# A graph layer with experts: two finished blocks after every third chunk instead of one

### Which function is being tuned?

```python
x = x + gnn(layernorm(x), conv_w, attn_l, attn_r, h_bias, src, dst, etype)
#   feat = einsum('ni,rhid->rnhd'); e = leaky_relu(el + er) of each edge
#   alpha = softmax of e over the edges of one target
#   h = segment_sum(alpha * feat_src, dst) + h_bias
x = x + moe(layernorm(x), router_w, w1, b1, w2, b2)
#   probs = softmax(tokens @ router_w.T); top 2 of 8, renormalized
#   out = tokens + sum over e of combine[:, e] * (gelu(tokens @ w1[e] + b1[e]) @ w2[e] + b2[e])
```

### What does the change do?

On TensorE, ScalarE and VectorE the step after a chunk is written twice where b is 2. Each of the two compares `done` with the chunk's last block for itself. The last chunk has b = 0.

```diff
@@ TensorE, end of chunk @@
                         close_cell()
-                        windows(eng, done, now & 31, lambda w: window(w, w))
+                        for _ in range(1 + (b == 2)):
+                            windows(eng, done, now & 31, lambda w: window(w, w))
@@ VectorE, end of chunk @@
-                        windows(eng, done, info & 31, lambda w: window(w, w))
+                        for _ in range(1 + (b == 2)):
+                            windows(eng, done, info & 31, lambda w: window(w, w))
```

### Where does the old version spend its time?

How to read it: one execution, slowest core, us unless ns; L and a number is a source line. 1 busy time by engine, 2 the same in 40 slices (tenths; PEclk the granted TensorE clock), 3 DMA queues, 4 the chain that set the end, 5 groups by cost and what they waited for, 6 DMA issues and landing times.

```text
span 1331.3 us, 26785 instructions
## 1 busy us (share of the span) xinstructions
PE 1116.9 (84%) x5811; PEld 812.6 (61%) x5812; DVE 953.5 (72%) x2713; ACT 607.8 (46%) x1867; POOL 594.9 (45%) x613
## 2 busy tenths in 40 slices
PE   0676999999605588899888999999889899999998
PEld 0263444444203366777677777777777777888887
DVE  8984887888844477677677677777777777566664
ACT  0732333333103355554554555555555555655554
POOL 0240000000367777777777777777777730000000
PEclk9997999999756799899999999999999999999999
DMA  7127545555455334334333343333334460000000
GB/s 243 62 43 239 226 201 203 224 194 215 160 155 168 98 102 108 102 105 109 104 105 105 104 108 105 101 107 104 107 102 109 101 57 9 14 16 16 16 16 6
DMA packets 73488, 148.62 MB, mean 112 GB/s; under 512 B 24121, under 2 KB 47810, under 8 KB 69298
## 3 DMA queue, kind: packets, MB, share of 16 engines
q0 software_dynamic: 25664, 71.30, 20.9%
q1 hardware_dynamic: 33415, 41.65, 9.8%
q10 hardware_dynamic: 14315, 34.77, 6.6%
HBM read 107.46 MB, written 40.94 MB: 111 GB/s over the span
## 4 chain that ended last, share of the span: by engine, by line
PE 32%; DVE 17%; issue 13%; POOL 4%; ACT 2%; DVEq 2%; ACTq 0%; DMA 0%; POOLq 0%
PE psh L1050 14%; PE py L999 8%; PE ph L986 6%; POOL G_second L870 2%; POOL G_third L870 2%; DVE rq L1337 1%; DVE xo L1295 1%; DVE rs L1339 1%; DVE rq L1338 1%; DVE xn L1341 1%; PE psW L1020 1%; ACT G_first L1150 1%; DVE xo L1303 1%; DVE xr L1322 1%; DVE xr L1318 1%
## 5 line engine op out<-in xcount | busy, mean ns | idle before, releaser
L999 PE MATMUL py<-w2s,hT 128*128 128x256 f32 x992 | 261.2, 386 | 14.2 <-ACT hT L1118 14.1
L986 PE MATMUL ph<-hacc,w1s 128*128 (+1 forms) x1984 | 262.0, 278 | 0.0
L986 PEld LDWEIGHTS ph<-hacc,w1s 128*128 128x128 f32 x1984 | 246.6, 191 | 20.9 <-issue 10.3
L1118 ACT ACTIVATE hT<-ph,b1s 128x128 f32<-128x128 f32 x496 | 150.4, 359 | 197.8 <-PE ph L986 197.8
L603 PE MATMUL psf<-wsb,stg 128*128 128x512 f32 x480 | 215.7, 603 | 10.7 <-ACT stg L650 10.7
L1295 DVE SCALAR_TENSOR_TENSOR xo<-py,comb,xo 128x256 f32 (+1 forms) x248 | 119.8, 483 | 121.6 <-PE py L999 79.5
L870 POOL DMA_INDIRECT G_first<-node_rows,ir x168 | 178.1, 1060 | 49.1 <-issue 46.0
L870 POOL DMA_INDIRECT G_second<-node_rows,ir x168 | 176.9, 1053 | 49.3 <-issue 46.3
L870 POOL DMA_INDIRECT G_third<-node_rows,ir x168 | 176.3, 1049 | 49.1 <-issue 47.1
L999 PEld LDWEIGHTS py<-w2s,hT 128*128 128x128 f32 x992 | 169.3, 191 | 33.8 <-ACT hT L1118 19.4
L603 PEld LDWEIGHTS psf<-wsb,stg 128*128 128x128 f32 x480 | 89.9, 192 | 112.9 <-issue 101.6
(11 more groups left out here) (264 smaller groups left out, 1457.7 us busy)
## 6 DMA issues: line engine op xcount, KB each, us to landing
node_rows<-fsb ACTq DMA_DIRECT2D x30, 1040.0 KB, 4.6
dlb<-slot_targets SPq DMA_DIRECT2D x34, 512.0 KB, 3.8
residual_rows<-xt SPq DMA_DIRECT2D x1, 3840.0 KB
xin<-residual_rows SPq DMA_DIRECT2D x30, 128.0 KB, 3.1
xt<-in_x_dram SPq DMA_DIRECT2D x1, 3712.0 KB
out_dram<-xo SPq DMA_DIRECT2D x29, 128.0 KB
G_first<-node_rows,ir POOLq DMA_INDIRECT x192
G_second<-node_rows,ir POOLq DMA_INDIRECT x168
```

Source lines behind the costliest of these rows:

```text
L986: mm = eng.matmul(ph[e % 2][:, hh * P:(hh + 1) * P], w1s[:, k, e, hh * P:(hh + 1) * P], hacc[:, bass.ds(r, 1), k * P:(k + 1) * P] .rearran ...
L999: mm = eng.matmul(py[e % 2][:, 0:D], hT[:, e % 2, hh, :], w2s[:, hh, e, :], start=(hh == 0), stop=(hh == KD - 1))
L1118: eng.activation(hT[:, e % 2, hh, :], ph[e % 2][:, hh * P:(hh + 1) * P], ACT.Gelu, bias=b1s[:, e, hh:hh + 1]).then_inc(s_ge, 1)
```

### How fast was the old version?

| | |
|---|---|
| Time, median of three | 1338.31 us |
| Profiled execution, its own time | 1333.11 us |
| Its span | 1331.3 us |
| TensorE busy | 1116.9 us (84%) |
| VectorE busy | 953.5 us (72%) |
| ScalarE busy | 607.8 us (46%) |
| GpSimd busy | 594.9 us (45%) |
| A gather into `G_third` from the loop (168 of them) | 1049 ns mean, 49.1 us idle before them, 47.1 of it issue |
| Expert matmuls, up (1984) and down (992) | 262.0 and 261.2 us |
| Granted TensorE clock, mean | 0.951 |

### What happened to the run time?

The kernel now needs 0.85% more time.

The changed kernel took 1351.2 us in the median (1343.93 to 1357.43, 11 runs), the kernel before 1338.36 us beside it (1333.49 to 1341.77, 11 runs): ratio 1.0085, interval 1.0059 to 1.011. The profiled execution took 1352.78 us with a span of 1351.0 us, 19.7 us over the span before. Of the 11 runs five took 1343.93 to 1345.51 us and six 1351.2 to 1357.43 us; the profiled one is of the longer kind, so its intervals show more loss than the 12.8 us between the medians.

What follows compares the result with a forecast made beforehand. TensorE was taken to bound the kernel; about 117 us removed from the end against 116 to 122 us added in the loop gave -1 to +5 us, less 1 to 4 us: 1337 us expected, range 1322 to 1350.

Steps and rivals of the forecast that it cites:

- TensorE sets the pace, and gathers don't: Loop of chunks: TensorE busy 90.28 of 100 us; gathers about 2 us per chunk quicker than their users, one 12.7 us wait.
- the move itself is neutral: Up to seven blocks leave the closing loop, about 117 us, and add 116 to 122 us in the loop of chunks.
- The gain of 1 to 4 us: Loop of chunks: an estimated 1 to 4 us saved, as chunks now run with GpSimd partly idle.
- the fast one: Loop of chunks: seven blocks fill TensorE's idle tenth, up to 5 us each: 1303 us; faster by over 0.5% given 0.25.
- total work is the same, and both places run back to back on all engines: Loop of chunks and closing loop: moved blocks cost about the same in either, so the sum is -1 to +5 us.
- the way to slower: Loop turns: held gather buffer and new branch cost 2 to 3 us each, 20 in all: 1358 us; over 0.5% slower 0.17.

### Why the prediction missed

The prediction was 1337 us, no change, with a range of 1322 to 1350; it came out at 1351.2 us, 0.85% slower (1.0059 to 1.011), just outside.

**The main cause.** The step behind a chunk is written out once more in TensorE's loop over the chunks, whose body grew from about 1710 to about 1960 instructions. The loop no longer stays in the engine between its turns: the packets of its instruction queue (q8) rose from 15 to 70, nine for each of the six returns and one for the longer program, and TensorE stands 2.64 to 3.09 us at each return; behind the gap it runs at the half clock (granted 0.51 from 1031 to 1038 us), so that 12 matmuls take 5.56 us, not 2.9. With the second block in a short inner loop on TensorE, and nothing else changed, the kernel took 1338.02 us, ratio to the kernel before 0.9996 (0.9977 to 1.0014), with 15 packets and no gap. With the original order and only a copy of the code in TensorE's loop that is jumped over, it took 1355.29 us, ratio 1.0116 (1.0097 to 1.0135), with 70 packets and a gap at each return. With the same copy ahead of the loop, so that the program is as long but the loop is not, it took 1339.34 us, ratio 1.0017 (0.9994 to 1.0041), with 16 packets. With a shorter copy that is jumped over, of three experts instead of eight (a body of about 1820), it took 1358.35 us, ratio 1.0173 (1.0125 to 1.0221), again with 70 packets and the gaps.

The Trainium skill bears on both parts of this. Its page "Runtime: NRT & Kernel Launch", section "Instruction fetch mechanics", says that TensorE's instruction memory holds 128 KiB, 2048 instructions, is refilled in blocks of 16 KiB, and that a branch to code that isn't there must wait for a fetch. The packets agree with the block (each is of 16384 bytes) and the gap with the wait. The step, between about 1710 and 1820 instructions, looks lower than the stated size, but agrees with it when whole blocks are counted. An estimate from these figures: 128 KiB is eight blocks of 256 instructions, and counted off from the start of TensorE's listing the loop's body lies across eight of them in the kernel before, with the inner loop and with the copy ahead of the loop, and across nine in the three kernels with a gap, which fetch nine packets in every turn. The same section speaks of a window of only two blocks. The kernel before does not bear that out for TensorE: it returned six times over about 1710 instructions, and between 501.62 and 1134.34 us no packet moved. "TensorE: Matmul & The Clock Gate" in the Trainium skill, Part 1, says that the idle array falls to half its clock and returns with activity; the rows at 0.51 and then 1.00 agree.

**Right: TensorE sets the pace, and gathers don't.** GpSimd stood 98.9 us for a free buffer in the changed kernel, and VectorE waited for gathered rows no longer than before (12.8 us, once, against 12.7).

**Right: the move itself is neutral.** The prediction held that the chunks gain what the closing loop loses, 16.6 to 17.4 us per block. The kernel that makes the move without the longer TensorE loop took 1338.02 us, and the interval of its ratio runs from 0.23% below the kernel before to 0.14% above. In it the last expert matmuls ahead of the loop's sixth return start 99.1 us later than before (1131.22 against 1032.09 us), 16.5 us for each of six moved blocks. The gain of 1 to 4 us that was taken off for chunks with GpSimd partly idle was an estimate, and no run separates it from nothing. Of the two ways to another time, the fast one (the blocks fill TensorE's idle time, 1303 us) is refuted by the same run: in it too, a wait of 1.07 us for the logits and 0.42 us of issue still stand behind the doubled block.

**Wrong: "total work is the same, and both places run back to back on all engines", taken for the whole price.** The sum priced instructions that are executed, and put what more code in the loop costs at nothing, without a reason. The term that was missing is the return of the loop. In the profiled executions the excess there is 2.7 to 4.2 us at each of six returns, net of the wait for the logits that now hides under it; by the medians (1351.2 against 1338.02 us with the inner loop) the loss is 13.2 us, 2.2 us per return.

**Right in size, wrong in cause: the way to slower.** The prediction named one, 2 to 3 us per turn and 20 us in all, and put it down to a held gather buffer and the new branch on all engines. Neither was it: with the second block in an inner loop on TensorE GpSimd still stood 83.8 us for a buffer, and all three engines made the second comparison in every turn, and the time was that of the kernel before. That its price per turn was near the measured one is luck, as it belongs to another mechanism.

**What stays open.** The gap is 4.4 to 4.9 us where the copy is jumped over and 2.6 to 3.1 us where it is executed. The packets differ there too: two of them start within each gap where the copy is jumped over (518.26 and 518.36 us, with the first matmul at 522.71 us), and one where it is executed (536.43 us, with the first matmul at 539.26 us). That the jump over the last code leaves less time for what comes to be fetched ahead agrees with this and was not tested. That the step is the ninth block, and so depends on where the body begins as well as on its length, comes out of the counts of the packets and of the listing alone; no run moved the body of the loop by a few instructions to see it. Why the changed kernel's runs fall into two groups, 1344 to 1345.5 and 1351 to 1357 us, is not shown.

### What carries over to other kernels?

Before a part is written out once more in a runtime loop, count the loop's instructions per engine, also those that are only jumped over: on TensorE a body of about 1710 was free to return to, one of about 1820 cost 21.6 us in six returns, and ones of about 1960 cost 12.8 us (executed) and 16.9 us (jumped over). A gap with the releaser "issue" at the first instruction of a turn, with more packets in an instruction queue than the kernel had before, is its sign; an inner loop over the same code takes it away. And moving whole units of work from one TensorE-bound stage to another that is just as bound by it changed nothing here, although the loop's busy table shows a tenth of idle time: that idle time comes from a chain that each chunk keeps.

### What did the runs show of the hardware?

- Code that is never executed can cost time if it lies in TensorE's loop: 250 instructions that are jumped over made the kernel 16.9 us slower, and a copy of 114 made it 21.6 us slower (1358.35 against 1336.71); the same 250 ahead of the loop made no measurable difference, and neither did a like copy in ScalarE's loop (ratio 1.0022, 0.9999 to 1.0044).
- The cost is a step and not in proportion: 70 packets with the long copy and with the short one, 15 without. Each packet is of 16384 bytes, and every turn past the step brings nine; below the step a turn brings none.
- The stall of 3 us has a second price, TensorE's half clock behind it: 12 matmuls of 128x260 took 5.56 us instead of 2.90 us. In turn the stall hides 1.5 us of waiting for VectorE and 0.43 us of issue that stood in the same place.
